# Order of the hyperbolic stage's start-up, and place of the late moments in five attention stages

**Trace summary.** One profiled execution on the slowest core, in us unless ns is written; L12 is line 12 of the kernel. 1 busy time (PEld: TensorE's weight loads), 2 busy tenths in 40 slices (PEclk: granted clock), 3 DMA queues, 4 the chain that ended last, 5 costly groups with the idle time before them and its releaser, 6 DMA issues. The chain is left out here.

```text
span 3432.7 us, 66821 instructions
## 1 busy us (share of the span) xinstructions
PE 2723.1 (79%) x21298; PEld 1692.8 (49%) x21298; DVE 2365.7 (69%) x5750; ACT 1838.2 (54%) x4167; POOL 1744.3 (51%) x2592
## 2 busy tenths in 40 slices
PE   2666666665788898688668879889999999758877
PEld 1344444443344565344334446557776676634446
DVE  5888888886577488556467758866666666656656
ACT  3888888883466411355346641134445554625546
POOL 2877777775343110555444311055555555755547
PEclk9877777785799899799779999989999999879989
DMA  2222221211333000333133300010000000033310
GB/s 70 45 56 56 56 55 51 50 42 36 65 70 67 23 1 3 83 75 73 32 68 67 72 23 1 2 43 1 0 0 0 0 0 0 15 66 76 75 32 26
DMA packets 136043, 135.16 MB, mean 39 GB/s; under 512 B 25232, under 2 KB 114128, under 8 KB 135504
## 3 DMA queue, kind: packets, MB, share of 16 engines
q1 hardware_dynamic: 134896, 131.25, 17.7%
q10 hardware_dynamic: 864, 0.39, 0.1%
HBM read 90.14 MB, written 39.85 MB: 38 GB/s over the span
## 5 line engine op out<-in xcount | busy, mean ns | idle before, releaser
L777 DVE TENSOR_REDUCE s_negmax<-s_S 128x4 f32<-128x1024 f32 (+1 forms) x512 | 550.5, 1087 | 288.3 <-PE s_S L644 154.3
L702 ACT ACTIVATE s_probsT<-s_S 128x1024 f32<-128x1024 f32 (+1 forms) x512 | 465.8, 917 | 319.5 <-PE s_S L665 307.4
L980 POOL TENSOR_TENSOR s_probs<-s_probs,s_rinv 128x512 f32<-128x512 f32 (+1 forms) x128 | 188.2, 1471 | 250.5 <-DVE s_rinv L1234 247.9
L1123 ACT ACTIVATE s_probs<-s_S,s_negmax 128x256 f32<-128x256 f32 (+1 forms) x512 | 209.1, 433 | 146.8 <-DVE s_negmax L1224 146.7
L537 POOL TENSOR_SCALAR_AFFINE_SELECT s_probsT<-s_probsT 128x512 f32<-128x512 f32 x256 | 162.0, 637 | 225.7 <-ACT s_probsT L702 220.0
L224 POOL TENSOR_TENSOR rstd<-rstd,neghalf 128x8 f32<-128x8 f32 (+5 forms) x36 | 76.4, 2122 | 391.7 <-DVE rstd L206 343.2
L1777 ACT ACTIVATE s_probs<-s_probs,s_shift,s_SA 128x256 f32<-128x256 f32 (+1 forms) x512 | 237.0, 537 | 0.0
L2131 PE MATMUL s_Y<-s_w,s_hid 128*128 128x512 f32 x512 | 230.3, 592 | 0.0
L665 PE MATMUL s_S<-s_qst,s_kst 51*128 51x256 bf16 (+1 forms) x2048 | 188.4, 265 | 40.6 <-DVE s_negmax L777 28.7
L644 PE MATMUL s_S<-s_kst,s_qst 48*128 48x256 bf16 (+1 forms) x2048 | 195.2, 273 | 23.6 <-DMA s_kst<-scratch 14.5
L1224 DVE TENSOR_REDUCE s_negmax<-s_S 128x4 f32<-128x512 f32 (+1 forms) x128 | 122.4, 956 | 132.7 <-PE s_S L1066 129.6
(11 more groups left out here) (370 smaller groups left out, 7498.4 us busy)
## 6 DMA issues: line engine op xcount, KB each, us to landing
scratch<-s_parts SPq DMA_DIRECT2D x192, 192.0 KB, 2.3
s_kst<-scratch SPq DMA_DIRECT2D x1152, 32.0 KB
s_qst<-scratch SPq DMA_DIRECT2D x768, 32.0 KB
s_qst<-scratch SPq DMA_DIRECT2D x192, 64.0 KB
X<-x SPq DMA_DIRECT2D x4, 512.0 KB, 6.1
s_w<-moe_w SPq DMA_DIRECT2D x2, 1024.0 KB, 5.5
out<-X SPq DMA_DIRECT2D x4, 512.0 KB
s_qst<-s_mT SPq DMA_DIRECT2D x96, 12.0 KB
```

The source lines that it names most:

```text
L702: nc.scalar.activation(probsT[:, p % PRING, :, 0:n], scores_view("e", p)[:, :, 0:n], ACT.Exp).then_inc(exp_done, 1)
L777: v_.tensor_reduce(out=negmax[:, j % 2, t, :, 2 * c4:2 * c4 + 2], in_=view, axis=AX, op=ALU.max, negate=True).then_inc(max_ready, 1)
L980: nc.gpsimd.tensor_tensor(pr, pr, rinv[:, r, :].unsqueeze(2).broadcast_to([P, HC, nk]), ALU.mult).then_inc(norm_done, 1)
L1123: ins = nc.scalar.activation(probs[:, r, h, 0:keys(u) * P], v[:, h // 2, h % 2, :], ACT.Exp, bias=negmax[:, r, h:h + 1], accum_out=rowsum[ ...
```

**Timings so far.**

- Median of 3 runs: 3439.6 us (3439.24 to 3442.71)
- The profiled execution: 3434.46 us
- Its span, first to last instruction: 3432.7 us
- Granted TensorE clock, mean: 0.893
- Busy share of the span: PE 79%, DVE 69%, ACT 54%, POOL 51%
- Hyperbolic stage, about: 10.7 to 811 us
- Rotation stages start at about: 815 and 1677 us
- Causal stages start at about: 1373 and 3022 us

**Computes.**

```
x = x + attn_a(layernorm(x))            # hyperbolic: below
x = x + ffn(layernorm(x))               # attention with rotated q, k + experts
x = x + attn_b(layernorm(x))            # causal, 16 heads of 8
x = x + ffn(layernorm(x))
x = x + attn_a1(layernorm(x))           # wide heads of 64
x = x + qlora(layernorm(x))
x = x + attn_b1(layernorm(x))           # causal, with biases
x = x + qlora(layernorm(x))

# attn_a: two kinds of scores, mixed per head and query
scores_euclid = q @ k.T / sqrt(8)
qn, kn = q / |q| * safe, k / |k| * safe
q_hyp, k_hyp = expmap0(qn), expmap0(kn)  # sinh(r) * u / r, and a time component
dist = arccosh(max(-inner(q_hyp, k_hyp), 1 + 1e-6))
scores = (1 - alpha) * scores_euclid - alpha * dist**2 / curv
y = softmax(causal(scores)) * spike_mask @ v
```

**Modification.** In the hyperbolic stage the first jobs are listed in another order: split 1 of sequence 0 comes before "x" and both "f" of sequence 1. VectorE makes piece 2 of sequence 0 directly behind piece 1, and pieces 3 to 5 behind split 0. ScalarE's second inverse root of sequence 0 follows split 0, and its clearings of both stacks of sequence 1 are put behind sequence 1's first inverse root. The late statistics are cut in three parts of ten, written out, at the head of VectorE's turns 0, 1 and 2 of sequence 0, with the late moments behind the third. In the narrow stages GpSimd's late power stands one frame sooner, in frame -2, behind the normalising of sequence 3.

```diff
--- before.py
+++ after.py
@@ -538,7 +538,6 @@
                                             pattern=[[0, 2], [0, 2], [1, P]], channel_multiplier=-1
                                             ).then_inc(cut_done, 1)
 
-                later = False
                 for f, r in steps:
                     if causal and pair(f, r) is not None:
                         cut(pair(f, r))
@@ -552,11 +551,10 @@
                         for i in range(NSTACK // 2, NSTACK):
                             nc.gpsimd.memset(kst[i][:, :, :], 1.0).then_inc(late_ones_made, 1)
                     if r == (6 if causal else 0) and 2 <= f + 1 + FRONT < NB:
-                        if not later and f + 1 == 0:
+                        x_normalise(f + 1 + FRONT)
+                        if f + 2 == 0:
                             moments_pool(pool, g, st, 1, LATE)
                             moments_done(pool, st, 1)
-                            later = True
-                        x_normalise(f + 1 + FRONT)
 
             @block.tensor
             def _(pe):
@@ -1341,7 +1339,7 @@
 
 
         early = [("x", 0), ("f", 0), ("f", 1)]
-        first_jobs = [(*at, 0) for at in early] + [("s", 0, 0)] + [(*at, 1) for at in early] + [("s", 1, 0)]
+        first_jobs = [(*at, 0) for at in early] + [("s", 0, 0), ("s", 1, 0)] + [(*at, 1) for at in early]
         jobs = Jobs([(0, 1, "x", 0, 2), (0, 2, "s", 0, 1), (1, 0, "f", 0, 2), (1, 2, "f", 1, 2), (2, 2, "u", 0, -1),
                      (3, 0, "w", 0, -1), (3, 2, "s", 1, 1), (4, 1, "o", 0, -1), (6, 1, "u", 1, -1),
                      (7, 0, "w", 1, -1), (7, 2, "o", 1, -1)],
@@ -1805,13 +1803,13 @@
                     if (kind, k, j) == ("f", 1, 0):
                         sigmoid_exp(0, 0)
                         inverse_roots(0, 0)
-                        zero_stack(1, 0)
+                    if (kind, k, j) == ("s", 0, 0):
+                        inverse_roots(0, 1)
                     if (kind, k, j) == ("f", 1, 1):
-                        inverse_roots(0, 1)
-                    if (kind, k, j) == ("s", 1, 0):
-                        zero_stack(1, 1)
                         sigmoid_exp(1, 1)
                         inverse_roots(1, 0)
+                        zero_stack(1, 0)
+                        zero_stack(1, 1)
                 v_copy(0, 0)
 
                 def body(b, par):
@@ -1974,21 +1972,24 @@
                         norms(0, 0)
                         gates(0)
                         front_operands(dve, v_, 0, 0, 1)
+                        front_operands(dve, v_, 0, 0, 2)
+                    if (kind, k, j) == ("s", 0, 0):
+                        for piece in range(3, 6):
+                            front_operands(dve, v_, 0, 0, piece)
                     if (kind, k, j) == ("f", 1, 1):
-                        for piece in range(2, 6):
-                            front_operands(dve, v_, 0, 0, piece)
-                    if (kind, k, j) == ("s", 1, 0):
                         norms(1, 1)
                         gates(1)
                         for piece in range(1, 5):
                             front_operands(dve, v_, 1, 1, piece)
 
-                halves_vector(dve, g, st, g.X, LATER, 6)
-                moments_vector(dve, g, st, 1e-5, NT + 2 * PAD, 1, tiles=LATER)
-
                 def body(b, par):
                     last = isinstance(b, int) and b == NB
                     for u in range(UN):
+                        if b == 0 and u < 3:
+                            n = (LATER.stop - LATER.start) // 3
+                            halves_vector(dve, g, st, g.X, slice(LATER.start + n * u, LATER.start + n * (u + 1)), n)
+                        if b == 0 and u == 2:
+                            moments_vector(dve, g, st, 1e-5, NT + 2 * PAD, 1, tiles=LATER)
                         for place, part in enumerate((lambda: scores(b, u),
                                                       lambda: exponent_shift(b, u),
                                                       lambda: [distance(b, u), t_copy(b, u)])):
```

**After the run.** New time over old: 0.9949, so faster.

| | before | changed |
|---|---|---|
| Median, side by side (6 runs each) | 3439.42 us | 3425.95 us |
| Range | 3439.05 to 3445.96 | 3420.46 to 3429.85 |
| Profiled execution / its span | 3434.46 / 3432.7 us | 3423.96 / 3422.2 us |
| Granted TensorE clock, mean | 0.893 | 0.898 |
| Busy share PE, DVE, ACT, POOL | 79, 69, 54, 51% | 79, 69, 54, 51% |

The ratio is 0.9949, interval 0.9939 to 0.996, that is 14 to 21 us less; the medians lie 13.5 us apart, the two profiled executions 10.5.

What follows compares the result with a forecast made beforehand. No engine is full; what counts is when the hyperbolic loop starts and TensorE's waits for GpSimd in the rotation stages. Terms -4.0, 2 x -4.3 and 0 sum to -12.6 us, from 3439.6 to 3427.0 us; range 3420 to 3432.5.

Steps and rivals of the forecast that it cites:

- Hyperbolic stage: The whole hyperbolic term: an earlier loop start and late statistics in thirds, -4.0 us, bounds -1.3 to -10.
- First split's subtraction at 30.35: Hyperbolic start-up: the first split's subtraction starts at about 30.35 instead of 33.05, VectorE's first refinement fitting ahead of it.
- The hold-up, 2.6 us: Hyperbolic start-up: GpSimd working beside VectorE's pieces 3 to 5 delays the second subtraction by 2.6 us, bounds 0 to 3.1.
- Rival 1: Hyperbolic start-up: VectorE isn't held up by GpSimd; logarithm at 59.9, term -6.6, total -15.2, 3424.4 us; chance 0.18.
- First matmul 58.3, logarithm 62.5, ScalarE's clearings late next: Hyperbolic loop start: stacks land at 58.3, but ScalarE's clearings put the first logarithm at 62.5 instead of 66.36.
- Subtraction of sequence 1, 7.7 sooner: Hyperbolic loop start: with only ten statistics ahead, the subtraction that started at 74.36 waits for ScalarE's part, 7.7 us sooner.
- Turns 1 and 2 give back 3.6: Hyperbolic loop: statistics and moments moved into it cost 0.6 in turn 1, 2.7 in turn 2, 0.3 beside GpSimd's pieces.
- The loop keeps the shift: Hyperbolic loop: once its even pace, 45.3 us a step, is reached, a sooner start is handed on whole to the stage's end.
- rival 2: Hyperbolic loop: turns 1 and 2 cost more or the shift is lost; term 0 to -1.3, total about -9, 3430.5; chance 0.13.
- Rotation stages: -4.3 each: Two narrow rotation stages: GpSimd's power one frame sooner lets TensorE turn sequence 4 sooner, -4.3 us each, bounds 0 to -5.9.
- rivals 3 and 4: Rotation stages' TensorE clock: slow frames cost or give 4.7 us each (0.12 and 0.13), or five more give 3450 (0.03).
- Causal stages: nothing: Two narrow causal stages: the power moves into idle time, TensorE still waits for the maxima's DMA; 0, bounds 0 and -1 each.

**Why the prediction was right, and where its terms were off.**

**Hyperbolic stage: mechanism right, size -5.5 instead of -4.0.** By its steps:
- *First split's subtraction at 30.35.* It came at 30.80. VectorE's refinement did not fit ahead of it, it ended just before, at 30.77; and this execution was 0.2 us later already at the projection read ahead of it.
- *The hold-up, 2.6 us.* It was 2.03. The pieces run beside GpSimd for its whole 3.1 us, but an operation that is held does its own 0.2 us of work too, and two that started before GpSimd did aren't held. The two errors partly cancel: the second subtraction was at 43.02, forecast 43.2. Rival 1 (no hold-up) is refuted by the rows above, and by the normalising moved away.
- *First matmul 58.3, logarithm 62.5, ScalarE's clearings late next.* 57.59 and 62.18 without a wait, and the kernel with earlier clearings showed the 1.9 us that they hold back.
- *Subtraction of sequence 1, 7.7 sooner.* 8.0 sooner, waiting for ScalarE as forecast.
- *Turns 1 and 2 give back 3.6.* Here the term was mis-sized: they gave back 2.6 up to the scores (8.0 - 5.4). From the subtraction to the first projection read are 68.86 - 66.32 = 2.54 us, before 76.84 - 74.36 = 2.48: turn 1 costs nothing, not 0.6, because ten statistics written out take 2.0 us and not the 2.4 read from the loop of six, and the matmul is waited for 1.80 anyway. In turn 2 the other 2.5 were paid, forecast 3.0 with the moments.
- *The loop keeps the shift.* It did: 45.1 us a step from the second copy on in both kernels, so rival 2 falls.

The Trainium skill ("SBUF — State Buffer", "Who interferes with whom") has the shared port pair as an exclusive lock that lasts for the whole instruction. The trace agrees for each single operation (1.21 us beside 1.15). For the whole stretch the prediction read 3.1 us from that rule, GpSimd's busy time; the rows make it 2.03, as only what a held operation takes beyond its own work is lost.

**Rotation stages: -4.3 each, measured -4.4 and -4.4.** In the six profiles without this part the turns of sequences 3 and 4 are 20.1 us apart on average in the first stage (19.4 to 20.5) and 19.7 in the second (18.9 to 19.9), in the seven with it 15.7 (15.1 to 16.2) and 15.3 (14.7 to 15.6). TensorE's rest of the wait is 1.84, forecast about 1.6. Of rivals 3 and 4 only the scatter is seen: the four frames behind take 79.6 to 83.4 us, those without the change 79.6 to 82.2. From its first turn to its last the first stage takes 259.3 us on average without this part and 253.8 with it, 5.5 less, and the second 257.8 and 255.0, 2.8 less. Together that is 8.3, so the gain at sequence 4 is kept to within a microsecond, but neither stage keeps exactly its 4.4.

**Causal stages: nothing, and nothing that can be told.** TensorE waits for the maxima's DMA as before.

**The sum.** The rows give -5.5 - 8.8 = -14.3 us, forecast -12.6; the timed ratio says -14 to -21. The forecast change lies just outside that interval, on the small side. Against the rows it is off by 1.7, of which 1.5 is what the hyperbolic term lacked, mostly the price of turns 1 and 2; the rest of the timed gain no term explains. That the 3427.0 us lie so near the measured 3425.95 is partly the luck of this median: the changed kernel's own runs spread over 9 us.

**Open.** Why the hyperbolic half times at 10 to 13 us when the rows show 5.5. The stage's tail differs by up to 3 us between profiles, with TensorE's granted clock (below), but the long tail is seen with and without the change.

**What to carry to other kernels.**

Where a loop goes at a fixed pace, a start-up is worth what its second round gains, not its first: the first copy here came 4.6 us later and the stage ended 5.4 sooner. When work is moved past a wait, move all that stands in front of the same instruction on each engine (order and statistics gave 2.7 and 1.2 alone, 5.7 together), and count what another engine does beside the moved piece. A long instruction without urgent readers, as GpSimd's power, belongs in front of a wait that would be there anyway.

**What the runs showed of the hardware.**

- **Two fills of GpSimd can hold a small operation of VectorE to their end, or not at all.** In the repeated profile of the kernel before, in the first rotation stage:

```profile
840.93 3.96 DVE L208 TENSOR_SCALAR mean<-mean 128x24 f32<-128x24 f32 x1
841.32 3.54 POOL L553 MEMSET s_kst<- 128x2048 bf16 x2
841.32 3.57 DVE L210 SCALAR_TENSOR_TENSOR rstd<-gap,rstd 128x24 f32<-128x24 f32 x1
```

Two moments instructions on 24 columns, about 0.2 us each elsewhere, end with the two fills of GpSimd, after 3.96 and 3.57 us. The same place in the changed kernel:

```profile
834.69 0.48 DVE L208 TENSOR_SCALAR mean<-mean 128x24 f32<-128x24 f32 x1
835.08 3.57 POOL L552 MEMSET s_kst<- 128x2048 bf16 x2
835.08 0.17 DVE L210 SCALAR_TENSOR_TENSOR rstd<-gap,rstd 128x24 f32<-128x24 f32 x1
```

Here line 208 got through, and line 210 ran its 0.17 us beside the fill. That points to line 208 as the one that is held, with line 210 only standing behind it. Over the two rotation stages of all thirteen profiles line 208 took 3.96 us 16 times and 0.47 to 0.48 ten times, and both happened in one and the same kernel (the one with the hyperbolic part only, first rotation stage); what decides is not shown. In all 26 places the turn of sequence 3 followed that of sequence 0 by 36.7 us where line 208 was held and by 36.0 where it was not, so the hold-up cost the stage 0.6 us.

- **One program, two clocks.** From the last value copy to the next stage's first turn the changed kernel took 35.5 us in one profile and 38.4 in another. The windows (columns as in the earlier trace rows) of the first, and then of the second:

```profile
777.50:795.00 17.50, 10.81 (x103) 6.97 (x107) 14.85 (x42) 13.48 (x26) 12.63 (x22) 0.80 0.00 0
795.00:813.00 18.00, 6.26 (x57) 4.36 (x45) 8.62 (x25) 2.20 (x7) 5.86 (x9) 0.67 0.16 46
```

```profile
777.50:795.00 17.50, 10.70 (x81) 6.69 (x82) 14.18 (x39) 13.31 (x26) 13.32 (x23) 0.66 0.00 0
795.00:813.00 18.00, 7.00 (x61) 5.02 (x59) 9.49 (x29) 2.64 (x6) 2.39 (x4) 0.69 0.14 39
```

The granted clock of the first stretch is 0.80 in one and 0.66 in the other, both mixes of the two levels, and the second got through 81 matmuls where the first got through 103. The kernel before shows the same pair the other way round: 38.3 us in its first profile, with 0.65 in the 17.5 us behind its last value copy, and 35.3 in the second, with 0.80. In all eight profiles with 0.80 there the tail took 34.9 to 35.5 us, in the five with 0.61 to 0.75 it took 36.6 to 38.4. The Trainium skill ("TensorE: Matmul & The Clock Gate", "What's actually happening") says that the moment of a change of level varies; the trace agrees, with up to 2.9 us at this one place, half of what the hyperbolic part gained in the rows.

- **Small pieces cost less written out.** Six statistics in the hardware loop take 1.44 us with some 0.24 idle between rounds, ten written out 2.02.
